# The seams into two attentions: half of the turning and projecting moved, and a gated attention with its biases and Silu taken apart

**Profile.** One profiled execution on the slowest core, in us unless ns is written; L12 is line 12 of the kernel. 1 busy time (PEld: TensorE's weight loads), 2 busy tenths in 40 slices (PEclk: granted clock), 3 DMA queues, 4 the chain that ended last, 5 costly groups with the idle time before them and its releaser, 6 DMA issues. The chain is left out here.

```text
span 980.9 us, 15220 instructions
## 1 busy us (share of the span) xinstructions
PE 839.4 (86%) x5084; PEld 512.2 (52%) x5091; DVE 480.1 (49%) x1049; ACT 340.4 (35%) x711; POOL 245.2 (25%) x216
## 2 busy tenths in 40 slices
PE   7988858799999999996857687897976499999994
PEld 4545535466666666664523232465555266667773
DVE  2674896422222222225799999126586422222224
ACT  3543311222222222220466566355321233333340
POOL 0005430111112111101066667005241122222210
PEclk9998976999999999999779999998996699999997
DMA  9406000002252344004600000000001146211104
GB/s 388 200 0 258 4 23 22 22 21 107 90 176 98 141 169 150 21 11 169 257 0 1 0 1 1 1 0 1 2 3 45 59 159 236 88 32 37 32 22 139
DMA packets 18253, 78.11 MB, mean 80 GB/s; under 512 B 2432, under 2 KB 9600, under 8 KB 12704
## 3 DMA queue, kind: packets, MB, share of 16 engines
q1 hardware_dynamic: 13792, 65.44, 18.1%
q0 software_dynamic: 4416, 12.06, 3.8%
HBM read 68.32 MB, written 9.18 MB: 79 GB/s over the span
## 5 line engine op out<-in xcount | busy, mean ns | idle before, releaser
L388 PE MATMUL ps<-big 128*128 (+1 forms) x554 | 248.2, 597 | 5.3 <-ACT big L927 3.9
L388 PE MATMUL ps<-big,fm 128*128 x736 | 166.7, 379 | 1.4 <-ACT fm L946 0.8
L388 PEld LDWEIGHTS ps<-big 128*128 128x128 f32 x554 | 102.4, 192 | 119.8 <-issue 119.8
L388 PEld LDWEIGHTS ps<-big,fm 128*128 128x128 f32 x736 | 136.2, 190 | 18.5 <-issue 1.9
L1154 POOL DMA_INDIRECT token_y<-rows,dest x46 | 45.5, 990 | 351.3 <-DVE rows L1473 351.3
L951 ACT ACTIVATE fm<-ps,eb_now 128x128 f32<-128x128 f32 x184 | 52.6, 370 | 114.0 <-PE ps L604 114.0
L1178 POOL TENSOR_TENSOR fm<-rows,big 128x1024 f32<-128x1024 f32 x32 | 76.0, 2377 | 61.5 <-DVE fm L1689 27.9
L1461 DVE TENSOR_SCALAR big<-ps 128x512 f32<-128x512 f32 x46 | 31.8, 692 | 114.4 <-PE ps L388 114.4
L939 ACT ACTIVATE big<-big 128x512 f32<-128x512 f32 x46 | 29.0, 629 | 151.7 <-DVE big L1461 151.7
L1473 DVE COPY rows<-ps 128x256 f32<-128x256 f32 x46 | 19.5, 425 | 125.3 <-PE ps L388 125.3
L1689 DVE TENSOR_TENSOR_SCAN fm<-ps,fm 128x512 f32<-128x512 f32 x64 | 74.8, 1210 | 3.4 <-ACT ps L1051 0.6
(11 more groups left out here) (227 smaller groups left out, 1129.3 us busy)
## 6 DMA issues: line engine op xcount, KB each, us to landing
big<-moe_gu SPq DMA_DIRECT2D x8, 2048.0 KB, 7.8
big<-moe_dn SPq DMA_DIRECT2D x16, 1024.0 KB, 5.2
big<-x SPq DMA_DIRECT2D x8, 1024.0 KB, 13.1
big<-moe_up SPq DMA_DIRECT2D x8, 1024.0 KB, 5.0
fm<-token_y SPq DMA_DIRECT2D x8, 512.0 KB, 5.5
l_c<-l_w SPq DMA_DIRECT2D x1, 3106.0 KB, 26.6
sorted_x<-rows SPq DMA_DIRECT2D x4, 512.0 KB, 2.9
ga_c<-ga_w SPq DMA_DIRECT2D x1, 1912.5 KB, 32.1
```

Of the source, the lines that this page charges most:

```text
L388: return nc.tensor.matmul(o, a, b, start=start, stop=stop_, **kw)
```

**Old kernel.**

- median of 3 runs: 986.51 us (984.93 to 986.52)
- profiled execution, its own time: 982.75 us
- its span: 980.9 us
- TensorE matmul, busy share of the span: 86%
- VectorE / ScalarE / GpSimd: 49% / 35% / 25%
- 68 to 95 us (end of pooling, first projections): TensorE busy 21.07 of 27.00 us, granted clock 0.81
- 95 to 150 us (first attention): TensorE 40.35 of 55.00 us, VectorE 47.11, GpSimd 21.40, granted clock 0.85
- 633 to 647 us (u of the gated attention): TensorE 13.52 of 14.00 us, granted clock 1.00
- 647 to 700 us (gated rounds, turning, projections): TensorE 45.28 of 53.00 us, ScalarE 29.30, granted clock 0.87
- 700 to 752 us (second attention): VectorE 42.36 of 52.00 us, TensorE 39.17

**Task.**

```python
# stage 1, pooling: 1024 tokens of 256 features
attn = einsum('hd,btwd->bhtw', q, k) / sqrt(256)
h = einsum('bhtw,btwd->bhtd', softmax(attn), v).mean(axis=1)
# stage 2, x = layernorm(h)
q, k, v = split(x @ W_w.T + W_b)              # 16 heads of 16
w = softmax(q @ k.T / 16 + causal + rel_bias)
y = x + (w @ v) @ proj_w.T + proj_b
h = h + layernorm(y) * ln_g + ln_b
...                                           # stage 3: experts
# stage 4, x = layernorm(h), mx comes from a state-space scan
u, zr, hx = split(mx @ mx_w.T + mx_b)         # 256, 384, 256
u = sigmoid(u); z, r = split(silu(zr))
a = softmax(qh @ kh.T + pos_bias + mask) @ v
g = silu(hx + (a * r) @ h_w.T + h_b)
h = h + x + u * (g - x)
# stage 5: layernorm(h), attention again, experts again
```

**Modification.** In the last pooling rounds TensorE turns the first half's normed rows and projects the first q block of the first attention; ScalarE tightens the weights and copies these columns there. In both softmax attentions the second half is turned behind the first tile's scores. GpSimd's additions of `ln_b` and of the projection bias move from ahead of the first attention into its tiles. In the gated attention the row biases of u and of hx come from two matmuls ahead of it, are kept in SBUF and are added by VectorE; Sigmoid works on pairs of tiles in SBUF, Silu on three tiles at once and then on single ones, instead of one in each round; `u * (g - x)` becomes `u * g` and `x * u`, the latter taken off ahead. The first half's norm no longer stands ahead of the second half's sums within the rounds, and the plain norm of `h` into `xh` moves behind the first q block of the second attention.

```diff
         ghr = big[:, tail + 512:tail + 1024].rearrange("p (b k n) -> p b k n", b=2, k=KD)
-        ghh = big[:, tail + 1024:tail + 1536].rearrange("p (b n) -> p b n", b=2)
+        bias_rows = big[:, tail + 1024:tail + 1536].rearrange("p (b n) -> p b n", b=2)
+        EARLY_SILU = 3
...
-            def turn_cols(n):
-                for half in range(2):
-                    turn_half(n, half)
...
                 j = half * QV_HALF + m
-                pe.wait_ge(tightened, 4 * (n + 1))
-                if j == 1:
-                    pe.wait_ge(cols_ready, (0, 3)[n] * 4 + 4)
+                if j == 0:
+                    pe.wait_ge(tightened, 4 * (n + 1))
+                if m == 0:
+                    pe.wait_ge(cols_ready, (0, 3)[n] * 4 + 2 * half + 2)
...
-                pe.wait_ge(cols_ready, (0, 3)[n] * 4 + 2)
                 for m in range(KD):
-                    project_q(n, w, 0, m)
+                    if m or n:
+                        project_q(n, w, 0, m)
...
                 scores_b(0)
+                pe.wait_ge(qv_taken, n * 2 * QV_HALF + QV_HALF)
+                turn_half((0, 3)[n], 1)
...
                         last.then_inc(xw_turned, 1)
...
                     last.then_inc(tok_turned, 1)
+                if i == T:
+                    pe.wait_ge(w_l0, 32)
+                    mm(ps[:, 7, 0:G], unpad, w0["bq"], True, True)
+                    mm(ps[:, 7, G:2 * G], unpad, w0["bk"], True, True).then_inc(bias_turned, 1)
+                    turn_half(0, 0)
+                if i >= 2:
+                    t = i - 2
+                    pe.wait_ge(tok_pooled, t + 1)
+                    for k in range(KD):
+                        last = nc.tensor.transpose(ps[:, 5, P * k:P * k + P], pooled[:, t % 2, P * k:P * k + P], ident)
+                    last.then_inc(pool_turned, 1)
...
                     last.then_inc(tok_out, 1)
-            pe.wait_ge(w_l0, 32)
-            pe.wait_ge(masks_ready, 1)
-            mm(ps[:, 7, 0:G], unpad, w0["bq"], True, True)
-            mm(ps[:, 7, G:2 * G], unpad, w0["bk"], True, True).then_inc(bias_turned, 1)
-            turn_cols(0)
+                if i == T:
+                    project_q(0, w0, 0, 0)
...
             pe.wait_ge(rot_ready, 2)
+            mm(ps[:, 5, 0:D], row["one"], row["u"], True, True)
+            mm(ps[:, 5, D:2 * D], row["one"], row["h"], True, True)
...
                 last.then_inc(zr_filled, 1)
-            pe.wait_ge(gbias_ready, 1)
+            pe.wait_ge(gbias_ready, 2)
...
                 for k in range(KD):
-                    mm(o, mxT[:, k, P * t:P * t + P], ga["mx"][:, k, 0:D], k == 0, False)
-                mm(o, row["one"], row["u"], False, True).then_inc(u_filled, 1)
+                    last = mm(o, mxT[:, k, P * t:P * t + P], ga["mx"][:, k, 0:D], k == 0, k == 1)
+                last.then_inc(u_filled, 1)
...
                     if t >= 2:
-                        pe.wait_ge(g_silu, t - 1)
+                        pe.wait_ge(g_pre, t - 1)
...
                         mm(o, mxT[:, k, P * t:P * t + P], ga["mx"][:, k, 640:896], k == 0, False)
-                    mm(o, row["one"], row["h"], False, False)
...
                     nc.tensor.transpose(ps[:, 2 + t % 2, 0:P], gsc[:, t % 2, :], ident).then_inc(g_turned, 1)
-            pe.wait_ge(g_done, T)
-            turn_cols(3)
+            pe.wait_ge(g_pre, T)
+            turn_half(3, 0)
...
-            def take_cols(n):
-                for half in range(2):
+            def take_cols(n, halves=(0, 1)):
+                for half in halves:
...
                     take_k(0, m)
+                take_cols((0, 3)[n], (1,))
...
                         nc.scalar.copy(xwT[:, i % 2, 4 * b:4 * b + 4].rearrange("p w n -> p (w n)"), ps[:, b, :]).then_inc(xw_copied, 1)
+                if i == T:
+                    act.wait_ge(w_l0, 32)
+                    act.wait_ge(tok_turned, T)
+                    tighten(w0)
...
                     nc.scalar.activation(a, a, ACT.Exp, scale=1.0 / 16).then_inc(tok_exp, 1)
+                if i == T:
+                    take_cols(0, (0,))
...
                     nc.scalar.copy(h[:, t, :], ps[:, 4, D:2 * D]).then_inc(h_ready, 1)
-            act.wait_ge(w_l0, 32)
-            tighten(w0)
-            take_cols(0)
...
                 nc.scalar.activation(o, ps[:, 6 + j % 2, :], ACT.Silu, bias=ga["mxb"][:, m:m + 1]).then_inc(zr_done, 1)
-            for t in range(T):
-                act.wait_ge(u_filled, t + 1)
-                nc.scalar.activation(ub[:, t, :], ps[:, 4 + t % 2, 0:D], ACT.Sigmoid).then_inc(u_done, 1)
-            for i in range(T + 3):
+            for j in range(T // 2):
+                act.wait_ge(u_done, 2 * j + 2)
+                nc.scalar.activation(ub[:, 2 * j:2 * j + 2, :], ub[:, 2 * j:2 * j + 2, :], ACT.Sigmoid).then_inc(u_gate, 1)
+            for i in range(T + 1):
...
                     nc.scalar.copy(gpT[:, t % 2], ps[:, 2 + t % 2, 0:P]).then_inc(g_copied, 1)
-                if i >= 3:
-                    t = i - 3
-                    act.wait_ge(g_out, t + 1)
-                    if t >= 2:
-                        act.wait_ge(g_delta, t - 1)
-                    nc.scalar.activation(ghh[:, t % 2], ps[:, 6 + t % 2, 0:D], ACT.Silu).then_inc(g_silu, 1)
-            act.wait_ge(w_l1, 16)
-            tighten(w1)
-            take_cols(3)
+                if i == T - 2:
+                    act.wait_ge(g_pre, EARLY_SILU)
+                    nc.scalar.activation(ya[:, 0:EARLY_SILU, :], ya[:, 0:EARLY_SILU, :], ACT.Silu).then_inc(g_silu, EARLY_SILU)
+            for t in range(EARLY_SILU, T):
+                act.wait_ge(g_pre, t + 1)
+                nc.scalar.activation(ya[:, t, :], ya[:, t, :], ACT.Silu).then_inc(g_silu, 1)
+                if t == T - 4:
+                    act.wait_ge(w_l1, 16)
+                    tighten(w1)
+            take_cols(3, (0,))
...
                                             ALU.subtract).then_inc(shifted, 1)
+                    if n == 0:
+                        if t % HT == 0:
+                            pool.wait_ge(normed, t + HT)
+                            pool.wait_ge(turned, t // HT * 2 + 2)
+                            pool.wait_ge(w_l0, 32)
+                        nc.gpsimd.tensor_tensor(h[:, t, :], h[:, t, :], w0["ln_b"], ALU.add).then_inc(h_shifted, 1)
+                        nc.gpsimd.tensor_tensor(xh[:, t, :], xh[:, t, :], w0["bo"], ALU.add).then_inc(resid_bias, 1)
...
-            pool.wait_ge(normed, T)
-            pool.wait_ge(w_l0, 32)
-            for t in range(T):
-                nc.gpsimd.tensor_tensor(h[:, t, :], h[:, t, :], w0["ln_b"], ALU.add).then_inc(h_shifted, 1)
-            pool.wait_ge(turned, 4)
-            for t in range(T):
-                nc.gpsimd.tensor_tensor(xh[:, t, :], xh[:, t, :], w0["bo"], ALU.add).then_inc(resid_bias, 1)
...
             for t in range(T):
+                pool.wait_ge(u_gate, t // 2 + 1)
+                nc.gpsimd.tensor_tensor(xh[:, t, :], xh[:, t, :], ub[:, t, :], ALU.mult).then_inc(g_less, 1)
+            for t in range(T):
+                pool.wait_ge(g_less, t + 1)
+                pool.wait_ge(h_plus_x, t + 1)
+                nc.gpsimd.tensor_tensor(h[:, t, :], h[:, t, :], xh[:, t, :], ALU.subtract).then_inc(g_less, 1)
+            for t in range(T):
                 pool.wait_ge(g_silu, t + 1)
-                nc.gpsimd.tensor_tensor(ghh[:, t % 2], ghh[:, t % 2], xh[:, t, :], ALU.subtract).then_inc(g_less, 1)
-                pool.wait_ge(g_less, t + 1)
-                nc.gpsimd.tensor_tensor(ub[:, t, :], ub[:, t, :], ghh[:, t % 2], ALU.mult).then_inc(g_delta, 1)
-                if t == HT - 1:
+                nc.gpsimd.tensor_tensor(ub[:, t, :], ub[:, t, :], ya[:, t, :], ALU.mult).then_inc(g_delta, 1)
+                if t == T - 3:
...
                 for m in range(KD):
-                    take_q(0, m)
+                    if m or not bias:
+                        take_q(0, m)
+                if not bias:
+                    for half in range(2):
+                        norm_to(xh, h, 0, half)
...
                         dve.wait_ge(projected, b0 + t + 1)
-                        if bias and t == 0:
-                            dve.wait_ge(resid_bias, T)
+                        if bias:
+                            dve.wait_ge(resid_bias, t + 1)
...
             for i in range(T + 2):
+                if i == T - 1:
+                    dve.wait_ge(w_l0, 32)
+                    dve.wait_ge(bias_turned, 1)
+                    for half in range(2):
+                        r = slice(64 * half, 64 * half + 64)
+                        last = nc.vector.tensor_copy(qk_bias[r, 0:4].rearrange("p (w m) -> p w m", w=2),
+                                                     ps[r, 7, 0:8].rearrange("p (w m a) -> p w m a", w=2, m=2)[:, :, :, half])
+                    link(last)
```

(56 more changed lines are left out.)

**After the run.** Faster: a run takes 1.5% less time than it did.

| | before | after |
|---|---|---|
| median of the device time | 986.51 us (984.93 to 989.56, 4 runs) | 971.6 us (970.6 to 975.42, 4 runs) |
| ratio | | 0.9846, 95% interval 0.9808 to 0.9884 |
| span of the profiled execution, its own time | 980.9, 982.75 us | 973.4, 975.42 us |
| end of pooling to first scores (68 to 95 / 65 to 92 us) | PE busy 21.07 of 27.00, clock 0.81 | 23.75 of 27.00, clock 0.94 |
| u block (633 to 647 us) | PE busy 13.52 of 14.00 | 11.10 of 14.00 |

What follows compares the result with a forecast made beforehand. TensorE was taken to set the time in both places, losing it at a seam and on small extra work. Sum: 986.5 - 3.6 (first attention) - 10 (gated attention and second seam) = 973 us, 80% range 967.5 to 980.

Steps and rivals of the forecast that it cites:

- the first seam: First attention, from the end of pooling to the first scores: net 3.6 us less.
- the gated attention with the second seam: Gated attention and the start of the second attention: net 10 us less.
- the second half's norm and turning out of TensorE's way: First attention: both no longer stand between turning half 0 and projecting, 4.0 us less.
- a later end of the pooling rounds: Last pooling round: ends about 1.4 us later, as turning half 0 stands ahead of the last pooling turn.
- the q block projected ahead: First attention: a quarter of the 7.19 us of projections is done beforehand, 1.8 us less.
- turning the second half behind the scores: First attention: it holds the next projections some 0.8 us.
- GpSimd's additions fit in the gap: First attention's tiles: sixteen adds should fit in GpSimd's idle time between subtraction and multiplication.
- The row biases: Gated attention, u block: eight row-bias matmuls of 0.69 us leave, exponentials start about 4.5 us earlier.
- The rounds: Gated attention: a round falls to about 2.7 to 3 us, set by TensorE alone; 4.5 us less over the rounds.
- the old round: Gated attention before: 3.65 us a round, with two table loads on ScalarE and another row matmul on TensorE.
- Four sums and one half suffice: 2.5 us more: Second attention's start: turning no longer waits for all eight sums and both halves, a further 2.5 us less.
- The exponential's table load behind the column copies: Second attention: the load of 1.28 us comes behind the second half's copies, costing 1.5 us.

**Why the prediction was right in its total, and where its steps missed.**

**The main cause.** The kernel went from 986.51 to 971.6 us mostly because sixteen row-bias matmuls left TensorE in the gated attention: eight in the block for u, eight in the rounds. With these alone put back into the new kernel, it took 988.17 us, 0.9999 of the old one (interval 0.9965 to 1.0033), and the stage from z and r to the end of the second attention grew by 13.5 us: 6.4 in the block for u, 6.8 in the rounds and 0.3 behind them. It was then 3.6 us longer than in the old kernel, so what else is new in this stage gains nothing without them gone, and costs 3.6 us. The second cause is the first attention's seam, 5.5 us, 4.4 of them from turning the second half behind the first scores.

**The total.** The prediction was 973 us: 3.6 us from the first seam and 10 from the gated attention with the second seam. Measured were 5.5 and 9.9, and the medians lie 14.9 us apart. Put alone into the old kernel, the first attention's part took 983.83 us and that of the gated attention with the second seam 976.69, beside 985.78; their stages were 5.5 and 9.7 us shorter.

**First seam: the gain was there, one loss wasn't.** The prediction gave 4.0 us for the second half's norm and turning out of TensorE's way. With both halves turned ahead of the projections again, all else new, the stage was 4.4 us longer: this term holds. The 1.4 us that it took off for a later end of the pooling rounds did not come, and this is the step that failed here. It priced the turning in the rounds at 1.8 us, its time before, at a granted clock of 0.61 (77 to 80 us). In the new kernel the same eight transposes take 1.07 us, as the granted clock is 1.00 in these rounds, where it was 0.70. ScalarE's exponential starts as far behind the pooled projection that the stage begins with, 4.30 us and 4.35 before, and the last pooled projection starts 9.88 us behind it, 10.17 before. One gain was missing from the sum: in the old kernel 2.6 us lay between the start of the last pooled projection (75.17) and the first half's turning (77.75), for the projection at half speed and the q and k bias rows; now the remaining projections start 1.0 us behind the last pooled projection, 1.6 us less. The 1.8 us for the q block projected ahead mostly did not show: from the start of the remaining projections to the first scores it is 10.49 us now and 10.56 before, because the granted clock was 0.57 from 78 to 82 us. With the second half's turning back in front, the same twelve projections took 6.01 us instead of 7.10. The 0.8 us for turning the second half behind the scores came out smaller: from the first scores to the end of the stage, with all else that moved there, it is 0.5 us longer. So 5.9 us were won up to the remaining projections, 0.1 from there to the first scores, and 0.5 lost behind them. GpSimd's additions fit in the gap as predicted: two of 0.72 us in each tile, with at least 0.38 us of idle time left behind them in each.

**The row biases: right in kind, mis-sized.** The prediction took 0.69 us each for the eight of the u block and said that exponentials start about 4.5 us earlier; the first gated scores start 6.3 us earlier and the exponentials 5.7, counted from the first matmul of z and r. A row bias costs 0.80 to 0.82 us in its place, since the neighbouring 128-row matmuls also start further from it, and 8 times 0.8 is 6.4.

**The rounds: right length, the old round misread.** A round was predicted at 2.7 to 3 us and took 2.51; from the first gated scores to the last h matmul (the last by `h_w`, for the last tile) 5.2 us were won (27.4 us, before 32.5), 4.5 predicted. The prediction took 3.65 us for the old round, the distance of ScalarE's table loads. TensorE's old round was 3.33 us, and it was busy 20.99 of 21.00 us there, so TensorE with its row matmul set it, and ScalarE fell behind beside it. It laid the gain to both the loads and the row matmul, and both had to go for the whole of it, but not alike. With Silu back in every round these 27.4 us became 30.1: TensorE ran at 2.51 us until its lead over ScalarE's 3.68 was used up, and the stage grew by 3.2 us. With the biases back and Silu batched, the round was 3.33 us again and the 27.4 us became 34.1, more than before, as the granted clock also was 0.50 for 9 us at the start of the rounds, in the old kernel for 2 us.

**Second seam: the step that failed.** "Four sums and one half suffice: 2.5 us more" came out with the wrong sign: from the last h matmul to the second attention's end it was 66.0 us before and is 67.6 after. The turning waited 4.46 us for the first half's norm, not 2.54, and the projections took 9.22 us, not 8.40 (granted clock 0.50 from 674 to 682 us). The prediction had counted which sums are needed, but not where they stand: before, sums and the first half's norm were done inside the rounds, the fourth sum 9.3 us ahead of the last h matmul's end, while now it runs 0.9 us ahead of it, the first half's norm 2.8 us behind it, and the other four sums behind that norm. With both halves turned ahead again, the second norm started 10.6 us behind the last h matmul, where before it was 5.4. With Silu in every round, the sums left where they are now, it was 10.2, so the late sums and not the batch of Silu made it late; no run put the sums alone back into the rounds, so their price stays open. The later turning is worth 3.6 us by the run with both halves turned ahead, and so the seam is 1.6 us slower instead of 5.2. The exponential's table load behind the column copies (1.5 us predicted) cost 0.9: the first exponential starts 4.7 us behind the scores, before 3.8.

So the second part's sum came out right by terms that cancel: 1.8 us more from the u block, 0.7 more from the rounds, and 2.6 less at the seam.

**What to carry to other kernels.**

A bias row added by a narrow matmul to each tile isn't free on the engine that bounds the stage: look at the starts of its neighbours with and without it, not at its own duration, and add the bias on an engine with idle time. When two engines run a loop at almost the same pace, read the round of each from its own rows: the one without idle time sets it, and a slower one can fall behind for several rounds before anybody waits. Price each by putting it back alone. Before moving work from inside a loop to behind it, check what it cost inside; here sums and a norm moved to the end of the rounds and behind them, and the seam got 1.6 us longer although half of the turning was taken out of it.

**What the runs showed of the hardware.**

- A 32-row matmul pair between 128-row ones costs 0.80 to 0.82 us, though it is listed with 0.69 us, and two 128-row matmuls of the same width take 0.44 us (7.07 / 32 each). The Trainium skill, "TensorE: Matmul & The Clock Gate", section "🎯 Why this matters for your kernels", says that one K=32 matmul takes as long as a K=128 one; these rows show nearly twice that in this mix. The second number comes from the u block without row biases; the first from the same block and from the rounds with them.
- A table switch on ScalarE takes 1.29 to 1.30 us from the start of the load to the start of the activation, in the new kernel (660.76 to 662.06) and with Silu in every round (657.30 to 658.59).
- VectorE's norm of four tiles took 1.38 us with GpSimd idle, 2.18 us with a tensor_tensor of GpSimd beside it for 1.45 us, and 3.15 us in the kernel before with GpSimd at work all through.
- More work in a thin stretch came at no cost here: the last pooling rounds went from a granted clock of 0.70 to 1.00 with the turning and a q block added, and from 10.17 us to 9.88. The low clock came later, 0.57 in the four microseconds behind them.
